# Rebuilding the joints between stages of a two-layer transformer kernel: order of the row loads, the sums of expert results, and a bias fold

## The diff under test

- GpSimd's two fills ahead of attention B (`before_b`) now also wait for the low parts of the last batch's transposed rows (`s_lo`).
- The spill of batch 3 and the load of batch 1 move from ahead of `blocks_in(0)` into the first batch of attention B.
- The results of batch 0 come in four transfers, one for each tile of 128 tokens, at both joints. At the first they are added and their statistics taken half by half.
- The value bias's fold (8 matmuls) moves ahead of the layernorm and its transposes, into bank 5; the dummy matmuls there go from 55 to 2 and 28.
- At the end `yg` has four places instead of three, so no load waits for a place. Batch 3 is weighted by ScalarE and added by GpSimd; VectorE adds batches 0, 1 and 2. Batch 2 comes and goes in two halves.
- The two weight transfers of an expert share one semaphore.

```diff
-                spill(b)
-                src = x_in[b + 2] if b + 2 < B else xd[b - 2]
-                sp.dma_start(x_of(b), rows(src)).then_inc(l_x[b % 2], 16)
+                if b < B - 1:
+                    spill(b)
+                    src = x_in[b + 2] if b + 2 < B else xd[b - 2]
+                    sp.dma_start(x_of(b), rows(src)).then_inc(l_x[b % 2], 16)
             blocks_in(0)
-            y_of(0, 0, 2)
+            for t in range(T):
+                y_of(0, 2, t, t + 1, l_yt[t])
             for b in range(B):
...
-                if 1 <= b < B - 1:
+                if b < B - 1:
                     spill(B + b - 1)
-                    sp.dma_start(x_of(b - 1), rows(xd[b + 1])).then_inc(l_x[(b - 1) % 2], 16)
+                    sp.dma_start(x_of(b + 1), rows(xd[b + 1])).then_inc(l_x[(b + 1) % 2], 16)
...
             blocks_in(1)
-            for b in range(B):
-                if b == 3:
-                    sp.wait_ge(s_cb, 8 * (B + 1))
-                y_of(1, b, b % 3)
-            for b in range(B):
-                sp.wait_ge(s_cb, 8 * (B + b + 1))
-                sp.dma_start(rows(out[b]), xr[:, b] if b < 2 else x_of(b)).then_inc(s_out, 16)
-            sp.wait_ge(s_out, 16 * B)
+            for t in range(T):
+                y_of(0, 0, t, t + 1, l_yt[t])
+            y_of(3, 3, 0, T, l_y3)
+            y_of(1, 1, 0, T, l_y1)
+            for h in range(2):
+                y_of(2, 2, 2 * h, 2 * h + 2, l_yh[h])
+            sp.wait_ge(s_cb, 8 * (B + 1))
+            sp.dma_start(rows(out[0]), xr[:, 0]).then_inc(s_out, 16)
+            sp.wait_ge(s_cb, 8 * (B + 2))
+            sp.dma_start(rows(out[1]), xr[:, 1]).then_inc(s_out, 16)
+            sp.wait_ge(s_cp, 2 * T)
+            sp.dma_start(rows(out[3]), x_of(3)).then_inc(s_out, 16)
+            for h in range(2):
+                sp.wait_ge(s_cb, 8 * (B + 2) + 4 * h + 4)
+                sp.dma_start(rows(out[2])[:, 2 * h:2 * h + 2], x_of(2)[:, 2 * h:2 * h + 2]).then_inc(s_out, 16)
+            sp.wait_ge(s_out, 16 * (B + 1))
...
             def before_b():
                 pool.wait_ge(s_op, 2 * B)
+                pool.wait_ge(s_lo, 2 * ln_s(B - 1) + 2)
...
             results_out(1)
+            for i in range(2 * T):
+                pool.wait_ge(s_gy, 8 * (B - 1) + i + 1)
+                if i % 2:
+                    pool.wait_ge(s_cp, i)
+                nc.gpsimd.tensor_tensor(x_of(3)[:, i // 2, :], x_of(3)[:, i // 2, :], yg[:, 3, i // 2, i % 2 * D:(i % 2 + 1) * D],
+                                        ALU.add).then_inc(s_cp, 1)
...
             experts(1)
+            act.wait_ge(l_y3, 16)
+            for i in range(2 * T):
+                part = yg[:, 3, i // 2, i % 2 * D:(i % 2 + 1) * D]
+                nc.scalar.activation(part, part, ACT.Copy, scale=gwk[:, 3, i % 2, i // 2:i // 2 + 1]).then_inc(s_gy, 1)
...
             experts(0)
-            for pick in range(2):
-                combined(0, 0, pick)
-            dve.wait_ge(s_cb, 8)
+            dve.wait_ge(s_bvw, 1)
+            nc.vector.tensor_copy(bvt, bank[:, 5, 0:D]).then_inc(s_rowb, 1)
+            dve.wait_ge(s_bvw, 2)
+            nc.vector.tensor_tensor(rowb[:, 1, :], rowb[:, 1, :], bank[:, 5, D:2 * D], ALU.add).then_inc(s_rowb, 1)
+            dve.wait_ge(l_x[0], 48)
             for h in range(2):
+                for t in (2 * h, 2 * h + 1):
+                    dve.wait_ge(l_yt[t], 16)
+                combined(0, x_of(0), 2, (2 * h, 2 * h + 1), 4 * h)
+                dve.wait_ge(s_cb, 4 * h + 4)
                 statistics(ln_b(0), h, x_of(0))
             normalized(ln_b(0), x_of(0))
             split_lo(ln_b(0))
...
-            for b in range(B):
-                for pick in range(2):
-                    combined(1, b, pick)
+            dve.wait_ge(l_xr, 32)
+            for t in range(T):
+                dve.wait_ge(l_yt[t], 32)
+                combined(0, xr[:, 0], 0, (t,), 8 * B + 2 * t)
+            dve.wait_ge(l_y1, 16)
+            combined(1, xr[:, 1], 1, tuple(range(T)), 8 * (B + 1))
+            for h in range(2):
+                dve.wait_ge(l_yh[h], 16)
+                combined(2, x_of(2), 2, (2 * h, 2 * h + 1), 8 * (B + 2) + 4 * h)
...
             experts(0)
-            unread(4, 55)
-            turned_in(ln_b(0))
             pe.wait_ge(w_lo, NPC)
             pe.wait_ge(l_rowb, 16)
             for k in range(KD):
-                ins = nc.tensor.matmul(bank[:, 6, k * P:(k + 1) * P], rowb[:, 0, k * P:(k + 1) * P], ident,
+                ins = nc.tensor.matmul(bank[:, 5, k * P:(k + 1) * P], rowb[:, 0, k * P:(k + 1) * P], ident,
                                        start=True, stop=True, is_transpose=True)
             ins.then_inc(s_bvw, 1)
+            unread(4, 2)
             pe.wait_ge(s_rowb, 1)
...
             ins.then_inc(s_bvw, 1)
+            unread(4, 28)
+            turned_in(ln_b(0))
```

More of the change, by code:

```diff
@@ L163, in build @@
         out_raw = at("out_raw", [P, KD, D], F32, W + 12288 + 2048)
-        yg = at("yg", [P, 3, T, 2 * D], F32, W)
+        yg = at("yg", [P, 4, T, 2 * D], F32, W)
         w_sg = at("w_sg", [P, 2, 2, KD, SHARED], F32R, at_byte["w_sg"])
@@ L335, in loaded @@
         def loaded(i):
-            return 16 * (KD if is_gu(i) else 1)
+            return 16 * (KD + 1 if FIRST_EX <= i < FIRST_B else 1)
         ex = list(range(FIRST_EX, FIRST_B))
@@ L349, in build @@
         l_x = [sem(f"l_x{i}") for i in range(2)]
-        l_pc = [sem(f"l_pc{i}") for i in range(NPC)]
+        l_pc = [sem(f"l_pc{i}") for i in range(FIRST_EX)]
+        l_ex = [sem(f"l_ex{e}") for e in range(E)]
+        l_pc += [l_ex[e] for e in range(E) for _ in range(2)]
+        l_pc += [sem(f"l_pc{i}") for i in range(FIRST_B, NPC)]
         l_sp = sem("l_sp")
@@ L356, in build @@
         l_ys = [sem(f"l_ys{i}") for i in range(NYS)]
-        l_yg = [sem(f"l_yg{i}") for i in range(3)]
+        l_yt = [sem(f"l_yt{t}") for t in range(T)]
+        l_yh = [sem(f"l_yh{h}") for h in range(2)]
+        l_y1 = sem("l_y1")
+        l_y2 = sem("l_y2")
+        l_y3 = sem("l_y3")
+        s_cp = sem("s_cp")
         l_xr = sem("l_xr")
@@ L514, in spill, with y_of @@
                 sp.wait_ge(l_sp, 16 * (n + 1))
-            def y_of(f, b, place):
-                src = ytd[b * 2 * L:(b + 1) * 2 * L, :].rearrange("(t p j) d -> p t (j d)", p=P, j=2)
-                sp.dma_start(yg[:, place], src).then_inc(l_yg[place], 16)
+            def y_of(b, place, t0, t1, semaphore):
+                src = ytd[(b * T + t0) * 2 * P:(b * T + t1) * 2 * P, :].rearrange("(t p j) d -> p t (j d)", p=P, j=2)
+                sp.dma_start(yg[:, place, t0:t1], src).then_inc(semaphore, 16)
             def edges_stacked(i):
@@ L595, in _ @@
                     rows_stacked(b, tau)
-                if 1 <= b < B - 1:
+                if b < B - 1:
                     spill(B + b - 1)
-                    sp.dma_start(x_of(b - 1), rows(xd[b + 1])).then_inc(l_x[(b - 1) % 2], 16)
+                    sp.dma_start(x_of(b + 1), rows(xd[b + 1])).then_inc(l_x[(b + 1) % 2], 16)
                 if b + 1 < B:
                     sp.wait_ge(s_cb, 8 * (b + 1))
-                    y_of(0, b + 1, 2)
+                    y_of(b + 1, 2, 0, T, l_y2)
                 for tau in range(4, NT):
@@ L915, in weighted @@
                 def weighted(b, i):
-                    act.wait_ge(l_yg[2], 16 * (b + 1))
+                    act.wait_ge(l_y2, 16 * b)
                     for t in (2 * i % T, 2 * i % T + 1):
@@ L1151, in tables_of_rows, with combined @@
                 tstep(nc.vector.scalar_tensor_tensor(pad_row[:, :], nvalid[:, :], 1.0, dp[:, :], ALU.add, ALU.mult))
[L1153 to L1168, removed]
+            def combined(b, x, place, tiles, done):
+                for pick in range(2):
+                    if pick:
+                        dve.wait_ge(s_cb, done + len(tiles))
+                    for t in tiles:
+                        nc.vector.scalar_tensor_tensor(x[:, t, :], yg[:, place, t, pick * D:(pick + 1) * D],
+                                                       gwk[:, b, pick, t:t + 1], x[:, t, :], ALU.mult, ALU.add).then_inc(s_cb, 1)
             def attention_a(b):
@@ L1490, in _ @@
             split_lo(ln_b(0))
[L1491 to L1494, removed]
             for b in range(B):
@@ L2015, in _ @@
             for k in range(KD):
-                ins = nc.tensor.matmul(bank[:, 6, k * P:(k + 1) * P], rowb[:, 0, k * P:(k + 1) * P], ident,
+                ins = nc.tensor.matmul(bank[:, 5, k * P:(k + 1) * P], rowb[:, 0, k * P:(k + 1) * P], ident,
                                        start=True, stop=True, is_transpose=True)
             ins.then_inc(s_bvw, 1)
+            unread(4, 2)
             pe.wait_ge(s_rowb, 1)
             for n, (k, c) in enumerate((k, c) for k in range(KD) for c in range(2)):
-                ins = nc.tensor.matmul(bank[:, 6, D:2 * D], bvt[:, k * P:(k + 1) * P], w_out[:, c, k, :].bitcast(F32),
```

(3 more changed lines are left out.)

## What the kernel has to compute

```python
x = x + attn_a(layernorm(x))      # linear attention in chunks of 64, 16 heads
x = x + ffn(layernorm(x))         # shared expert + 2 of 8 experts
x = x + attn_b(layernorm(x))      # causal softmax attention, 16 heads, biases
x = x + ffn(layernorm(x))         # the same weights again

def ffn(x):
    probs = softmax(x @ gate_w.T)
    w, sel = top_k(probs, 2);  w = w / w.sum()
    out = silu(x @ shared_gate.T) * (x @ shared_up.T) @ shared_down.T
    y = einsum('nei,ehi->neh', silu(g) * u, expert_down)    # g, u: the 8 experts
    return out + einsum('neh,ne->nh', y, combine(w, sel))
...
def attn_b(x):
    qkv = x @ qkv_w.T + qkv_b
    ...
    return out @ out_w.T + out_b
```

## The kernel as it stood

| quantity | before |
|---|---|
| time, median of 3 (lowest to highest) | 911.27 us (911.1 to 915.88) |
| the profiled execution's own time | 912.41 us |
| its span in the profile | 910.7 us |
| mean granted TensorE clock | 0.957 of full speed |
| TensorE busy (matmul) | 808.0 us, 89% |
| VectorE busy | 588.4 us, 65% |
| ScalarE busy | 385.7 us, 42% |
| GpSimd busy | 256.3 us, 28% |
| chain that ended last | PE 58%, DVE 16%, issue 10%, ACT 7%, POOL 5%, DMA 4% |

### Its profile

The page is one execution under the profiler, slowest core; times in us unless marked ns, Lnnn a source line. Parts: engine busy times, 40 slices in busy tenths (PEclk is TensorE's granted clock), DMA queues, the critical chain, the costliest instruction groups (busy, mean ns, idle before and its releaser), DMA issues.

```text
span 910.7 us, 16932 instructions
## 1 busy us (share of the span) xinstructions
PE 808.0 (89%) x5709; PEld 596.0 (65%) x5709; DVE 588.4 (65%) x1758; ACT 385.7 (42%) x868; POOL 256.3 (28%) x349
## 2 busy tenths in 40 slices
PE   6999999999986999979889898998899889799980
PEld 5868768868854888836446644674467445698970
DVE  5777677686664666546847775678567855655545
ACT  4436346255220555503554346435543552155540
POOL 2010313013022334411441444144414320344340
PEclk9999999999988999989999979999999999899995
DMA  9999203004003333224300540055004300433328
GB/s 286 302 283 274 71 1 94 1 1 151 1 7 116 101 112 111 89 87 114 96 1 1 164 155 9 0 160 164 4 1 140 91 5 1 131 110 118 117 76 278
DMA packets 61324, 91.59 MB, mean 101 GB/s; under 512 B 7992, under 2 KB 45880, under 8 KB 61240
## 3 DMA queue, kind: packets, MB, share of 16 engines
q1 hardware_dynamic: 54040, 71.23, 26.6%
q0 software_dynamic: 6816, 18.75, 6.4%
q10 hardware_dynamic: 384, 0.52, 0.2%
HBM read 36.60 MB, written 41.29 MB: 86 GB/s over the span
## 4 chain that ended last, share of the span: by engine, by line
PE 58%; DVE 16%; issue 10%; ACT 7%; POOL 5%; DMA 4%; SPq 0%; POOLq 0%; DVEq 0%; ACTq 0%
PE bank L1523 13%; PE bank L1941 5%; PE bank L1758 4%; PE bank L1709 4%; POOL ytd L658 4%; PE bank L1543 3%; PE bank L1778 3%; PE bank L1608 3%; PE bank L1866 3%; PE bank L1571 3%; PE bank L1921 2%; PE bank L1826 2%; DVE st L982 2%; DMA big<-ks 1%; PE bank L1529 1%
## 5 line engine op out<-in xcount | busy, mean ns | idle before, releaser
L658 POOL DMA_INDIRECT ytd<-ys,ydest x78 | 74.8, 959 | 137.2 <-ACT ys L869 134.1
L1758 PE MATMUL bank<-w_ex,xT 128*128 x468 | 95.7, 340 | 2.9 <-DVE xT L1326 0.9
L636 POOL DMA_INDIRECT xsd<-xf,sidx x64 | 64.6, 1010 | 116.8 <-DVE sidx L1101 78.4
L624 POOL TENSOR_TENSOR rstd<-vl,cst 128x2 f32<-128x2 f32 x32 | 24.1, 752 | 241.8 <-DVE vl L987 241.8
L1543 PE MATMUL bank<-ident 128*128 128x512 bf16 x363 | 90.2, 389 | 0.0
L1758 PEld LDWEIGHTS bank<-w_ex,xT 128*128 128x128 f32 x468 | 74.1, 190 | 8.9 <-issue 8.1
L1523 PE MATMUL bank<-xt,w_sg 128*128 128x512 f32 x288 | 74.4, 408 | 4.5 <-ACT xt L743 4.5
L1778 PE MATMUL bank<-w_ex,hT 88*128 x468 | 75.8, 298 | 2.5 <-ACT hT L862 2.2
L1778 PEld LDWEIGHTS bank<-w_ex,hT 88*128 88x128 f32 x468 | 60.4, 189 | 11.1 <-issue 9.6
L1523 PEld LDWEIGHTS bank<-xt,w_sg 128*128 128x128 f32 x288 | 53.5, 193 | 20.2 <-ACT xt L743 5.7
L1331 DVE TENSOR_TENSOR hT<-bank,hT 88x256 fp32r<-88x256 f32 x78 | 32.8, 420 | 44.2 <-ACT hT L862 44.2
(11 more groups left out here) (221 smaller groups left out, 1788.7 us busy)
## 6 DMA issues: line engine op xcount, KB each, us to landing
xsd<-rowb SPq DMA_DIRECT2D x3, 5590.0 KB, 45.2
xg<-xsd SPq DMA_DIRECT2D x78, 130.0 KB, 2.2
yg<-ytd SPq DMA_DIRECT2D x8, 1024.0 KB, 6.5
big<-edge SPq DMA_DIRECT2D x32, 128.0 KB, 2.7
big<-xt SPq DMA_DIRECT2D x64, 64.0 KB, 2.1
big<-ks SPq DMA_DIRECT2D x56, 64.0 KB, 2.6
xd<-xb SPq DMA_DIRECT2D x6, 512.0 KB, 3.1
ex_raw<-in_gu_t SPq DMA_DIRECT2D x16, 176.0 KB, 6.0
```

Source lines behind the costliest of these rows:

```text
L636: pool.indirect_dma_start(xsd, bass.IndirectOffsetOnAxis(sidx[:, n % 2, j, t:t + 1], 0), xf[:, t, :], None).then_inc(l_sc, 16)
L658: pool.indirect_dma_start(ytd, bass.IndirectOffsetOnAxis(ydest[:, j:j + 1], 0), ys[:, j % NYS, :], None).then_inc(l_ys[j % NYS], 16)
L1758: ins = nc.tensor.matmul(bank[:, 2 + j % 2, 0:2 * I], xT[:, j % 2, a, k, :], w_ex[:, bass.ds(w + (c * KD + k) * 2 * I, 2 * I)], start=(n = ...
```

## Forecast, written ahead of the run

The stages are bound by TensorE, which at the joints idles or runs dummies while other engines work in series. Savings of 5.3 + 7.5 + 1.5 = 14.3 us give 897.0 us, 8 times in 10 between 893 and 902 us.

## Measured

The edit saved 1.5% of the run time.

The changed kernel takes 898.28 us (median of 4 runs, 894.15 to 906.56), the kernel before 911.87 us (4 runs, 911.1 to 915.88). The ratio is 0.9849, 95% interval 0.9803 to 0.9895: some 14 us less, between 10 and 18. The profiled execution took 897.11 us, its span is 895.0 us. Before and after execute nearly the same work; the mean granted TensorE clock differs between executions of one kernel (the four of the changed kernel: 0.972, 0.955, 0.971, 0.965 for 897.11, 906.56, 894.15, 899.44 us), and the time largely follows it. So single totals that differ by 2 or 3 us say little, and what follows is read from stretches between two fixed events.

A forecast was written before the change was run, and what follows sets the result against it.

The forecast's parts named there:

- three terms: Savings forecast at three places: into experts(0) 5.3 us, into attention B 7.5 us, at the kernel's end 1.5 us.
- First joint: Into experts(0): normalization without GpSimd's fill beside it saves 2.3 us, gathers issued first save 3.0 us; together 5.3 us.
- two causes: Into experts(0): GpSimd's fill slows two tiles' normalization (3.01 against 0.73 us); store and reload of x delay the first block (3.03 us).
- Second joint: Into attention B: loading and summing in halves saves 2.7 us, moving the bias fold ahead saves 4.8 us; together 7.5 us.
- The fold's part: Into attention B: the bias fold moved ahead no longer stands between transposes and query projection; 4.8 us fall away.
- The split's part: Into attention B: only one half's sum (1.7 us) and statistics stand behind the last transfer; 2.7 us less.
- The end: Kernel's end: a quarter of the sums moves off VectorE and they start some 2 us earlier; counted as 1.5 us saved.
- case for a slower kernel: Attention B's first batch at half clock, waiting some 15 us, and GpSimd's adds blocking VectorE: 914 us; slower by over 0.5%: 0.02.
- the moved store and reload of x cost nothing: Attention B's first batch: spill and load of x, between row stacks four steps ahead of use, should cost nothing.

## Review

### Why the prediction was right on the total and wrong at the end of the kernel

The kernel became 14 us faster (911.87 to 898.28 us, ratio 0.9849, interval 0.9803 to 0.9895), and the prediction was 897.0 us with a range of 893 to 902. The main cause is the shortening of the two joints around the first expert stage. Put alone on the kernel before, the first (GpSimd's fill held back, the row gathers ahead of the store and reload of x) gave 5.3 us (2.3 to 8.3). Both together, with the kernel's end left as it was, gave 14.4 us (9.5 to 19.4; ratio 0.9842, 0.9787 to 0.9896).

That the total came out as forecast is in part luck. One of the three terms had the wrong sign, 3.6 us off; the first joint gave 1.8 us more than forecast, and 4.8 us came from attention B, for which the prediction had nothing.

**First joint, predicted 5.3 us.** Its two causes were right and are shown one by one. VectorE's normalization beside GpSimd's fills took 3.01 us and takes 0.74 with the fills held back, also when that is the only change. The wait of 3.03 us for the first block stayed (3.44 us) with the fills alone held back, and vanished once the gathers stood first. The term was undersized: in the traces this joint and the expert stage behind it fell from 141.1 us to 134.0 in the changed kernel and to between 131.4 and 133.8 in four others with the same joint, 7.1 to 9.7 us. In the changed kernel 5.7 us of it lie ahead of the first block and 1.4 us in the expert stage. The surplus goes with the granted clock behind an idle TensorE. Before, the time from 284 to 300 us, around that wait, had a mean clock of 0.89; in the changed kernel it had 1.00. Where the gain was 8 us or more, the clock did not fall behind the normalization either, and the first 12 matmuls there took 3.3 us in place of 4.94.

The Trainium skill's page "SBUF — State Buffer", section "Who interferes with whom", says that VectorE and GpSimd share a pair of ports, that operations like this `tensor_scalar` can use it, and that whoever comes first holds it for its whole instruction. The trace agrees: a 1.89 us fill began 0.07 us ahead of VectorE's pair of operations, a second fill of 1.08 us followed at 256.61, and the pair ended at 257.84, 0.15 us behind the second.

**Second joint, predicted 7.5 us, measured 6.3 us** (18.64 to 12.38 us from the load of the results to the query projection). The fold's part, predicted 4.8 us, was 4.4 to 4.5 us in that stretch, whether it was added alone to the kernel before (14.14) or left in while the load was made whole again (14.20). The split's part was predicted at 2.7 us, since only one half's sum and statistics were to stand behind the last transfer; it is 1.8 us. The mis-sized step is that one: the second half's sum never waited for a transfer. VectorE's work for both halves, sums and statistics, is serial from the first tile on, and the split only brought the first tile earlier (3.46 us behind the issue, where one transfer took 5.28), at the price of slower short groups (twice 1.80 us for 3.38).

The fold alone also shows why a stretch is not a total: with only the fold moved the kernel had a ratio of 0.9986 (0.9956 to 1.0017), 1.3 us with an interval from minus 1.5 to 4.0. The work that followed took its place in a period at the half clock (0.50, which is 1.2 GHz, from 408 to 412 us), and the query projection's first matmuls took 5.49 us in place of 3.79.

**The end, predicted 1.5 us faster, was 2.1 us slower.** This is the step that failed. The gain was to come from a quarter of the sums moving off VectorE and from its starting some 2 us earlier. Both happened (the start by 2.8 us), and the end still grew from 22.1 to 24.2 us. Batch 3's results were loaded ahead of batch 1's for the slower pair of engines, so VectorE was done with batch 0 at 877.7 and idled 5.24 us. Then GpSimd's adds held it up: eight sums took 5.59 us, and 3.38 where GpSimd was quiet. ScalarE is not the one: its last operation ended at 883.55, GpSimd's last add at 887.46. Of VectorE's sums from 882.94 on, six filled all of the 4.5 us to 887.46, where at 3.38 us for eight they would take some 2.5; the next eight, begun when GpSimd was done, took 3.49 us. With the sums of batch 3 given back to VectorE, the loads untouched, both losses vanish: the last sum ends 18.8 us behind the first load and not 21.15, and the end takes 21.36 us (before 22.09, with three engines 24.20). So the new order and the split loads and stores are worth 0.7 us, and the help of the two engines costs 2.8. That GpSimd's adds might block VectorE was named in the prediction, but only in its case for a slower kernel, and the sum left it out. The same page and section of the Trainium skill says that a VectorE instruction with two inputs in SBUF meets a GpSimd instruction that reads SBUF; these sums are such instructions on both sides, and 5.59 against 3.38 us agrees.

**What stays open.** The three joints give 11.2 us in the traces, and the profiled pair differs by 15.7. Another 4.8 us lie in attention B and the second experts, 476.7 us before and 471.9 after, and there in attention B alone: its four batches, shared expert and routing included, took 378.3 us and 373.1, the second experts 98.4 and 98.8. The granted clock goes with it. Added up from its readings over every 4 us, TensorE had the half clock for some 29 us of attention B before and some 12 us after, and over the eight traces the longer attention B takes (373.1 to 380.3 us), the more half clock it has (12 to 37 us), but for close neighbours. What makes the clock fall there, and whether the change has a part in it, the traces don't decide: the five kernels with the fold ahead have 12 to 26 us of it, the three without 26 to 37.

Nor do the parts put alone add up to the whole: 5.3 us for the first joint, 1.3 for the fold and 1.8 for the split of the load (this one from a stretch) make 8.4 us, where both joints together gave 14.4 with an interval down to 9.5. The mean clock over all executions differs the same way. It was 0.960 before (19 runs), 0.961 with the first joint alone (10) and 0.959 with the fold alone (10), but 0.966 with the whole change, 0.966 with both joints and the kernel's end left as it was, and 0.969 with batch 3's sums on VectorE (4 each). Whether the two joints together keep the clock up, or few runs deceive, is not shown.

That the moved store and reload of x cost nothing was right as far as the traces show: with the first joint alone, which holds them, the stretch has 478.1 us, and 479.3 in a kernel that has them in the old place.

### What to carry to other kernels

Before a third engine is given part of a job, look at what its instructions share with the engine that is to be relieved. Here GpSimd took 8 of 32 sums and slowed 8 others by two thirds, and VectorE had idle time in which it could have done them. When a load is split so that work can start early, count what stands in series behind the first part, not behind the last: the gain is how much earlier the first part lands, less the cost of shorter groups. And when work leaves a gap between stages, what comes next may run in the slow clock period that the moved work had filled.

### What the runs showed of the hardware

Whether the clock falls behind a pause of TensorE differs between traces of the same code. At the first joint with the fills held back, 12 matmuls of 128x512 took 3.3 us in four traces and 4.61 and 4.80 us in two. From 256 to 264 us the granted clock was 1.00 throughout in these four, and 0.70, then 0.88 in the trace with 4.80 us. That is 1.5 us at one joint, as much as the prediction's term for the end.

The total follows the mean granted clock closely. Eighteen executions of the kernel before, on one chip, lay between 906.25 us at 0.966 and 919.0 us at 0.950. So two executions of unchanged code differed by 12.8 us, nearly what the change gained. Only stretches between two events, or many runs, tell effects of 2 us apart here.
